# Attention and a two-expert mixture on one core: the first block table's hops spread over three steps, and layer-norm rows written by GpSimd instead of VectorE

### Which function is being tuned?

```python
x = x + attention(layernorm(x))        # 32 sequences x 256 tokens, E = 128, 16 heads of 8
x = x + ffn(layernorm(x))              # 8 experts, the two best of each token

# attention: token 0 of a sequence attends to all 256; two windows of 32 tokens attend within
# themselves; every other token gets the output bias alone
# ffn, for each token:
gate_logits = x @ gate_kernel                          # 128 -> 8
top_k_weights, top_k_indices = lax.top_k(gate_logits, 2)
softmax_probs = softmax(top_k_weights)
y_n = (silu(x @ w0[n]) * (x @ w1[n])) @ wo[n]          # 128 -> 256 -> 128, fp32
output = sum of softmax_prob * y_n over the two chosen experts
```

### What does the change do?

Three things move. The four writes of the normalised rows leave VectorE (there in the step after the power) for GpSimd (directly behind the power, after a drain). GpSimd's split of one expert's weights, steps 7 to 14, moves from behind that power to in front of it. And the three trips of the first table, which stood in steps 14 and 15 and used PSUM bank 7 together with the ranks, use a stretch of bank 6 and are spread over steps 14, 15 and 16: in each step TensorE's part stands just ahead of the expert scores and VectorE's part at the end of the step. Since turning x1's rows overwrites bank 6, that turn waits for VectorE's part in these three steps, and the ranks no longer wait for the table.

```diff
-            def scale2(t):
+            def normalise2(t):                      # GpSimd
                 pool.wait_ge(stats2_ready, t + 1)
-                need(pool, xn2_ready, t)
-                g.tensor_tensor(rstd2[:], var2[:], half_power[:], ALU.pow).then_inc(scale2_ready, 1)
+                g.tensor_tensor(rstd2[:], var2[:], half_power[:], ALU.pow)
+                pool.drain()
+                for j in range(NB):
+                    last = g.tensor_scalar(XP[:, t * NB + j, XN:XN + E], XP[:, t * NB + j, X1:X1 + E],
+                                           mv2[:, j, 0:1], rstd2[:, j:j + 1], ALU.subtract, ALU.mult)
+                last.then_inc(xn2_ready, 1)
...
                 if has(s - 6):
                     scatter_tile(s - 6)
-                if has(s - 2):
-                    scale2(s - 2)
                 if 7 <= s < 7 + NE:
                     rest_weights(s - 7)
+                if has(s - 2):
+                    normalise2(s - 2)
...
-            def normalise2(t):                      # VectorE
-                dve.wait_ge(scale2_ready, t + 1)
-                for j in range(NB):
-                    last = v.tensor_scalar(XP[:, t * NB + j, XN:XN + E], XP[:, t * NB + j, X1:X1 + E],
-                                           mv2[:, j, 0:1], rstd2[:, j:j + 1], ALU.subtract, ALU.mult)
-                last.then_inc(xn2_ready, 1)
...
-                if has(s - 3):                      # VectorE, step s
-                    normalise2(s - 3)
-                if s == BATCHES[EARLY][-1] + 6:
-                    place_blocks(0)
...
-                if s == BATCHES[EARLY][-1] + 6:
-                    write_table(0)
...
-                if s == BATCHES[EARLY][-1] + 5:
+                if s == EARLY_TILES + 4:            # step 14, end of VectorE's step
                     keep_counts(0)
                     count_blocks(LOW_EARLY)
+                if s == EARLY_TILES + 5:
+                    place_blocks(LOW_EARLY)
+                if s == EARLY_TILES + 6:
+                    write_table(LOW_EARLY)
...
             def turn_x2(t):                         # TensorE, end of step t + 2
                 need(pe, top_ready, t)
+                if t == EARLY_TILES + 2:
+                    pe.wait_ge(n_ready, 1)
+                if t == EARLY_TILES + 3:
+                    pe.wait_ge(Z_ready, 1)
+                if t == EARLY_TILES + 4:
+                    pe.wait_ge(table_ready, 1)
                 pe.wait_ge(xn2_ready, t + 1)
...
             def score_experts(t, fill=0):           # TensorE, middle of step t + 3
                 pe.wait_ge(x2T_ready, t + 1)
                 keep_busy(6, fill)
+                if t == EARLY_TILES + 1:
+                    count_rows(0)
+                if t == EARLY_TILES + 2:
+                    first_numbers(LOW_EARLY)
+                if t == EARLY_TILES + 3:
+                    tabulate(LOW_EARLY)
...
             def rank_tokens(m):
-                if m > EARLY:
-                    pe.wait_ge(table_ready, 1)
...
-                if s == BATCHES[EARLY][-1] + 6:     # TensorE, step s
-                    tabulate(0)
...
-                if s == BATCHES[EARLY][-1] + 5:
-                    count_rows(0)
                 if has(s - 2):
                     turn_x2(s - 2)
-                if s == BATCHES[EARLY][-1] + 5:
-                    first_numbers(LOW_EARLY)
```

More of the change, by code:

```diff
@@ L183, in preln_attention_moe_kernel, with table_bank @@
         Y = F[:, 4]
+        def table_bank(u):
+            return F[:, 6, NB * NK:NB * NK + 16 + POS] if u == LOW_EARLY else F[:, 7, 0:16 + POS]
         def up_bank(b):
@@ L211, in preln_attention_moe_kernel @@
                              "Z_done", "zctx_ready", "O_done", "x1_ready"))
-        stats2_ready, scale2_ready, xn2_ready, T2_done, x2T_ready, LG_done, top_ready = (
-            sem(n) for n in ("stats2_ready", "scale2_ready", "xn2_ready", "T2_done", "x2T_ready", "LG_done", "top_ready"))
+        stats2_ready, xn2_ready, T2_done, x2T_ready, LG_done, top_ready = (
+            sem(n) for n in ("stats2_ready", "xn2_ready", "T2_done", "x2T_ready", "LG_done", "top_ready"))
         onehot_ready, sgap_ready, tanh_ready, rank_done, dst_ready, base_ready = (
@@ L446, in _ @@
                     scatter_tile(s - 6)
-                if has(s - 2):
-                    scale2(s - 2)
                 if 7 <= s < 7 + NE:
                     rest_weights(s - 7)
-            scale2(NT - 1)
+                if has(s - 2):
+                    normalise2(s - 2)
+            normalise2(NT - 1)
             scatter_tile(NT - 5)
@@ L593, in _ @@
                     act.wait_ge(masks_ready, 1)
+                m = batch_ending(s - 5)
+                if m is not None:
+                    keep_base(m)
                 if has(s - 3):
@@ L597, in _ @@
                     keep_qk(s)
-                m = batch_ending(s - 5)
-                if m is not None:
-                    keep_base(m)
                 m = batch_ending(s - 4)
@@ L669, in statistics2 @@
                 dve.drain()
+                need(dve, xn2_ready, t)
                 gather(stats2, mv2)
@@ L672, in statistics2 @@
                     gather(stats1, mv1)
-                need(dve, scale2_ready, t)
                 dve.drain()
@@ L805, in keep_counts @@
                 for r, to in enumerate((c_all0, c_all1) if k else (c_early0, c_early1)):
-                    v.scalar_tensor_tensor(to, c_first, -float(P), F[0:NE, 7, 2 * r:2 * r + 1], ALU.mult, ALU.add)
+                    v.scalar_tensor_tensor(to, c_first, -float(P), table_bank(LOW_FULL if k else LOW_EARLY)[0:NE, 2 * r:2 * r + 1], ALU.mult, ALU.add)
                 if k == 1:
-                    v.tensor_copy(pad_at[:], F[0:NE, 7, 0:4:2]).then_inc(pad_ready, 1)
+                    v.tensor_copy(pad_at[:], table_bank(LOW_FULL)[0:NE, 0:4:2]).then_inc(pad_ready, 1)
                 dve.drain()
@@ L830, in place_blocks @@
                 dve.wait_ge(cum_done, u + 1)
-                v.tensor_copy(c_cum, F[0:NE, 7, 1:2])
+                v.tensor_copy(c_cum, table_bank(u)[0:NE, 1:2])
                 v.tensor_tensor(c_a, gold, c_first, ALU.add)
@@ L846, in write_table @@
                 if u in (LOW_EARLY, HIGH_EARLY):
-                    v.tensor_copy(table_f[:, r], F[0:2, 7, 16:16 + POS])
+                    v.tensor_copy(table_f[:, r], table_bank(u)[0:2, 16:16 + POS])
                 else:
-                    v.tensor_tensor(table_f[:, r], table_f[:, r], F[0:2, 7, 16:16 + POS], ALU.add)
+                    v.tensor_tensor(table_f[:, r], table_f[:, r], table_bank(u)[0:2, 16:16 + POS], ALU.add)
                 dve.drain()
@@ L924, in _ @@
                     numbers()
-                if s == BATCHES[EARLY][-1] + 5:
+                if s == EARLY_TILES + 4:
                     keep_counts(0)
                     count_blocks(LOW_EARLY)
-            normalise2(NT - 2)
+                if s == EARLY_TILES + 5:
+                    place_blocks(LOW_EARLY)
+                if s == EARLY_TILES + 6:
+                    write_table(LOW_EARLY)
             global_context(NT - 1)
@@ L941, in _ @@
                     classes(LB - 1)
-                if b == 3:
-                    normalise2(NT - 1)
                 if b == 5:
@@ L1115, in count_rows @@
                 for r in range(2):
-                    last = mm(F[0:NE, 7, 2 * r:2 * r + 1], base[0:1, r], ones_row[:, 0:1], start=True, stop=True)
+                    last = mm(table_bank(LOW_FULL if k else LOW_EARLY)[0:NE, 2 * r:2 * r + 1], base[0:1, r], ones_row[:, 0:1], start=True, stop=True)
                 last.then_inc(cnt_done, 1)
@@ L1121, in first_numbers @@
                 pe.wait_ge(n_ready, u + 1)
-                mm(F[0:NE, 7, 1:2], before[:], exp_col[0:NE, 5:6], start=True, stop=False)
-                mm(F[0:NE, 7, 1:2], ones_e[:], gold, start=False, stop=True).then_inc(cum_done, 1)
+                mm(table_bank(u)[0:NE, 1:2], before[:], exp_col[0:NE, 5:6], start=True, stop=False)
+                mm(table_bank(u)[0:NE, 1:2], ones_e[:], gold, start=False, stop=True).then_inc(cum_done, 1)
             def tabulate(u):
                 pe.wait_ge(Z_ready, u + 1)
-                mm(F[0:2, 7, 16:16 + POS], vals[:], Z[:, 1], start=True, stop=False)
-                mm(F[0:2, 7, 16:16 + POS], one_zero[:], Z[:, 2], start=False, stop=True).then_inc(table_done, 1)
+                mm(table_bank(u)[0:2, 16:16 + POS], vals[:], Z[:, 1], start=True, stop=False)
+                mm(table_bank(u)[0:2, 16:16 + POS], one_zero[:], Z[:, 2], start=False, stop=True).then_inc(table_done, 1)
             def turn_x(b):
```

### What does the profiler show before the change?

How to read it: one execution, slowest core, us unless ns; L and a number is a source line. 1 busy time by engine, 2 the same in 40 slices (tenths; PEclk the granted TensorE clock), 3 DMA queues, 4 the chain that set the end, 5 groups by cost and what they waited for, 6 DMA issues and landing times.

```text
span 471.8 us, 12934 instructions
## 1 busy us (share of the span) xinstructions
PE 431.9 (92%) x3600; PEld 350.6 (74%) x3614; DVE 310.2 (66%) x1421; ACT 255.1 (54%) x818; POOL 255.5 (54%) x319
## 2 busy tenths in 40 slices
PE   3799999999999995998998999999999999999994
PEld 1577777776767774676687777788888888888883
DVE  4358888988888885545456877755555555555552
ACT  3677767676767773322244444455555555555551
POOL 4033225566666666210457777666666666666655
PEclk9999999999999997555589999999999999999997
DMA  6825001111111111250124666677554444544410
GB/s 165 216 88 205 2 2 47 47 47 48 47 48 47 49 47 45 75 154 2 45 81 149 194 199 206 200 221 212 179 155 116 131 130 117 143 134 126 132 33 20
DMA packets 43715, 50.73 MB, mean 108 GB/s; under 512 B 7018, under 2 KB 37998, under 8 KB 43646
## 3 DMA queue, kind: packets, MB, share of 16 engines
q1 hardware_dynamic: 34974, 28.65, 22.5%
q0 software_dynamic: 8672, 21.25, 12.7%
HBM read 26.25 MB, written 24.82 MB: 108 GB/s over the span
## 4 chain that ended last, share of the span: by engine, by line
PE 56%; issue 16%; POOL 8%; DVE 7%; POOLq 4%; ACT 3%; DMA 2%; SPq 1%; DVEq 1%; ACTq 0%
PE F L1193 12%; PE F L1170 8%; PE F L1171 6%; PE F L1172 6%; PE F L1183 6%; POOL low_rows L357 4%; POOLq L341 3%; PE F L1142 3%; PE F L1070 2%; POOL rstd L340 2%; PE F L1012 2%; PE F L1089 2%; DMA high_rows<-xg 1%; PE F L1082 1%; PE F L1039 1%
## 5 line engine op out<-in xcount | busy, mean ns | idle before, releaser
L562 ACT ACTIVATE sil<-F 128x256 f32<-128x256 f32 x140 | 53.6, 383 | 115.5 <-PE F L1172 115.4
L869 DVE TENSOR_TENSOR hid<-sil,F 128x256 f32<-128x256 f32 x140 | 58.8, 420 | 84.6 <-ACT sil L562 83.6
L1193 PE MATMUL F<-W,hT 128*128 x560 | 90.2, 284 | 1.6 <-ACT hT L572 0.9
L368 POOL DMA_INDIRECT out_dram<-xg x70 | 67.9, 970 | 40.2 <-issue 27.6
L368 POOL DMA_INDIRECT high_rows<-xg x70 | 68.1, 973 | 37.9 <-issue 24.0
L1193 PEld LDWEIGHTS F<-W,hT 128*128 128x128 f32 x560 | 74.4, 193 | 3.7 <-issue 2.2
L357 POOL DMA_INDIRECT low_rows<-XP,dst x64 | 63.4, 991 | 24.3 <-issue 20.7
L1170 PE MATMUL F<-W,x_hi 128*128 x140 | 69.0, 493 | 0.3 <-issue 0.2
L347 POOL TENSOR_TENSOR rstd<-var,half_power 128x4 f32<-128x4 f32 x16 | 16.5, 1031 | 86.2 <-DVE var L675 86.2
L1171 PE MATMUL F<-W,x_hi 128*128 x140 | 56.3, 402 | 0.0
L1172 PE MATMUL F<-W,x_lo 128*128 x140 | 56.1, 401 | 0.0
(11 more groups left out here) (197 smaller groups left out, 823.5 us busy)
## 6 DMA issues: line engine op xcount, KB each, us to landing
xg<-low_rows SPq DMA_DIRECT2D x70, 130.0 KB, 2.6
xg<-high_rows SPq DMA_DIRECT2D x70, 130.0 KB, 2.1
XP<-_attn_hidden_states_dram SPq DMA_DIRECT2D x16, 256.0 KB, 5.3
W_in<-in_L_ffn_w_kernel_dram SPq DMA_DIRECT2D x2, 1024.0 KB, 7.8
low_rows<-pad_rows SPq DMA_DIRECT2D x9, 130.0 KB, 1.9
high_rows<-pad_rows SPq DMA_DIRECT2D x9, 130.0 KB, 2.5
high_rows<-xg POOLq DMA_INDIRECT x70, 3.1
out_dram<-xg POOLq DMA_INDIRECT x70, 2.3
```

Of the source, the lines that this page charges most:

```text
L368: g.indirect_dma_start(to, bass.IndirectOffsetOnAxis(ap=xg[:, q, col:col + 1].bitcast(u32), axis=0), src, None, bounds_check=last, oob_is_ ...
L562: s_.activation(sil[:, b % NUP], up_bank(b)[:, 0:H], ACT.Silu).then_inc(sil_ready, 1)
L869: v.tensor_tensor(hid[:, b % NUP], sil[:, b % NUP], up_bank(b)[:, H:2 * H], ALU.mult).then_inc(hid_ready, 1)
L1193: last = mm(Y[:, 0:E], hT[:, b % 2, c * P:(c + 1) * P], w2_[:, bass.ds(expert * (HC * E) + c * E, E)], start=(c == 0), stop=(c == HC - 1))
```

### What were the times without the change?

| | |
|---|---|
| time, median of 3 runs | 478.16 us (473.06 to 486.64) |
| the profiled execution: its own time / its span | 473.49 us / 471.8 us |
| busy, share of the span: PE / DVE / ACT / POOL | 92% / 66% / 54% / 54% |
| granted TensorE clock, mean of the span | 0.936 of full speed |
| chain that ended last, by engine | PE 56%, issue 16%, POOL 8%, DVE 7%, POOLq 4% |
| one block's load (xg from low_rows), issue to landing, median | 2.6 us |
| VectorE's four normalised-row writes of one step | 1.11 us |

### Faster or slower?

Run time went up by 5.5%.

The changed kernel takes 512.20 us (median of 4, 500.07 to 533.31) against 478.89 us for the kernel before. The ratio is 1.055, with a 95% interval of 1.038 to 1.072: slower.

A forecast was written before the change was run, and what follows sets the result against it. It took TensorE's clock, lowered by a step-14 idle, and the attention-step loop through GpSimd and VectorE as limits. 478 - 19 + 4 + 6 = 469 us; with GpSimd's share partly hidden early, 467 us, range 453 to 478.

The forecast's parts named there:

- the size of one write: GpSimd's four 128x128 writes in the attention loop: 0.28 us from the nearest row, 1.2 us for four, drain about 0.4.
- the strongest way to a loss: GpSimd's writes take twice the estimate, steps grow over a microsecond, first-block wait drops the clock: 484 us; slower by over 2%, 0.11.
- +0.4 us in a step with the weight split moved out: Attention loop: writes and drain enter, 1.26 us split leaves; +0.4 us in eight steps, up to +1 in five, 6 in all.
- the sum: Whole kernel: 478 - 19 + 4 + 6 = 469 us; 467 us if early steps hide part of GpSimd's share.
- The first table's stall: Step 14, TensorE idle 3.71 us awaiting normalised rows, clock falling to 0.50; removing idle and slow clock gives about 19 us.
- The fear that the clock would fall at the first block: End of step 16: the wait for the first block's load can still lower TensorE's clock for a while.
- The first block's load: End of step 16: table written a step later, so the load, 2.6 us to landing with issue, shows; costs 4 us.
- 15 us net: Spread table, steps 14 to 16 and first blocks: 19 us gained, less 4 us for the first block's load.

### Why was the prediction wrong?

**The main cause.** The changed kernel is 5.5% slower because GpSimd writes the normalised rows inside the loop that ties one attention step to the next. With these writes alone given back to VectorE, the kernel took 469.8 us, 2.9% less than the kernel before; with these writes alone moved to GpSimd, the old kernel took 527.0 us, 9.0% more. Between 0.971 and the changed kernel's 1.055 lie 8.4% of 479 us, some 40 us.

**The step that failed: the size of one write.** The prediction took 0.28 us for a 128x128 write on GpSimd, from a mask operation of the same shape that had run there, and so 1.2 us for the four of a tile. It measured 0.79 us each and 3.1 us for the four, 2.6 times the estimate; VectorE had needed 1.1 us. In every tile of the changed kernel GpSimd's four writes took 3.12 to 3.16 us, while VectorE was busy for anything from 1.06 to 2.54 us of them, so what VectorE did beside them made no visible difference. The prediction did name slow writes as the strongest way to a loss, but at twice its estimate and 484 us, below every time of the changed kernel (500 to 533 us). The Trainium skill, "GPSIMD Engine Reference", section 4.1 (Engine selection), sends elementwise work to VectorE, and this case agrees; it also calls GpSimd's operations with one input "roughly line-rate" against VectorE, and here the trace differs: 50.1 us against 17.8 us for the same 64 writes, each with one tensor input and two scalar columns.

**What followed in the loop.** The prediction had +0.4 us in a step with the weight split moved out and up to +1 us in one without, 6 us in all. On GpSimd alone, the stretch from one tile's power to the end of the next tile's shift grew by 2.11 us (6.30 against 4.19 us), although the split had left it. With TensorE's clock held at 1.00 by filler products (products that nobody reads), six of them at the wait, the steps took 13.9 us on average; in a run with less filler, the six steps at 1.00 took 13.3 us. The kernel before had 11.9 us at 1.00. So the longer loop, with whatever the filler adds, is worth 1.4 to 2 us a step by this estimate, 20 to 28 us over 14 steps, and with the clock held the kernel still took 489.1 us, 4.1% more than the one before. The place decides: with the same writes behind the next tile's scale, still on GpSimd and still 0.79 us each, the kernel took 468.0 us, 3.7% less than before.

**What was not in the sum: the clock during attention.** GpSimd's expanded queries stand behind its writes, so TensorE waited for them in nine steps, up to 2.3 us. In the profiled execution the granted clock fell to 0.66 from 40 to 48 us, about the first tile's writes, and was 0.50 to 0.78 in every step from 92 to 265 us, where a step took 14.5 to 20.5 us. That execution took 522 us; the three of 500 to 507 us had a mean clock of 0.90 over the span, against 0.94 in the profiled execution of the kernel before. The prediction let the clock fall only at the end of step 16. That these waits can be the cause is shown by filling them: then the clock was 1.00 from 51 to 232 us. The Trainium skill, "TensorE: Matmul & The Clock Gate", Part 1, says that the default state is throttled and that activity releases it; the trace agrees. By difference the clock's part would be what is left, some 12 to 20 of the 40 us, but the time does not show it apart: holding the clock took the ratio only from 1.055 to 1.041, some 7 us with the filler's own cost in it, and the intervals (1.038 to 1.072 and 1.023 to 1.059) overlap. Nor are the writes the clock's only cause: with the writes back on VectorE it also fell in the profiled execution, to 0.50 from 32 to 40 us and in several later steps, with waits of TensorE of 1.8 us at most from 30 to 200 us. Why one execution has more of it than another stays open.

**What was right.** The first table's stall is gone: TensorE's idle of 3.71 us in step 14 no longer appears. With the spread table alone, steps 14 and 15, measured from variance to variance, took 10.97 and 12.01 us at full clock, against 17.04 and 21.53 us in the kernel before. The fear that the clock would fall at the first block was right too: it was 0.65 there in the same run. The first block's load was over-sized, though: 4 us was taken, and the changed kernel shows a wait of 1.4 us for it.

**What the table is worth stays open.** 15 us net was predicted. The spread table alone gave a ratio of 0.990 (0.961 to 1.019), which neither shows nor excludes 15 us; with the weight split moved ahead of the power as well it was 0.971 (0.956 to 0.986). The two together also show with the writes on GpSimd: 1.055 with them against 1.090 without. That is 3 to 3.5% of the time, 14 to 17 us, both ways, but each ratio has an interval of about 1.5 points or more to either side. What share the moved split has in that was not separated.

### What carries over to other kernels?

Before work goes to another engine, time that operation there in a row of the same operands, not of the same shape; where there is none, the range has to hold several times the nearest row. Work put behind a value that the next stage awaits is paid in every turn of the loop, even on an engine that is idle for nearly half of the span (GpSimd was busy in 54% of it before): put it behind the last thing that others wait for. And when a loop gets longer, look at what TensorE waits for in it, since its clock may add to the loss.

### What did the runs show of the hardware?

An elementwise write of 128x128 fp32 with two per-partition scalars took 790 ns on GpSimd, with medians of 785 to 792 ns in the five kernels that had it there, while a subtraction of two 128x512 tensors took 1.26 to 1.29 us there, 2.5 ns for an element of a partition against 6.2 ns. A long wait was not needed for a lowered clock: in the changed kernel's profiled execution TensorE's waits for GpSimd in the attention stage were nine, of 2.3 us at most, against the one of 3.71 us in the kernel before, and its granted clock was 0.50 to 0.78 from 92 to 265 us of it; with twelve products a step more that nobody reads, six of them at that wait, it was 1.00 from 51 to 232 us.
